# Moving the separable waves, the late units' high halves, a LayerNorm and two expert merges in a two-layer gated attention kernel

### What is the reference?

```python
# cross-attention with 16 heads and a relation of boxes
emb = box_relational_embedding(boxes)          # sin and cos of 100 * log-distances, 2 frequencies
g = relu(einsum('bnmd,hd->bhnm', emb, Wg) + bg)
a = q @ k^T / 8                                 # q from layernorm(x), k and v from ctx
mn = softmax(log(clip(g, 1e-6)) + a)
x = x + tanh(g_xattn[0]) * ((mn @ v) @ Wo.T + bo)
# feed-forward: self-attention across the batch rows (4 heads), LayerNorm,
# then 8 experts, top 1, capacity 512 tokens each
y1 = ln(z + mha(z)) * ln1_g + ln1_b             # z = layernorm(x)
h = einsum('ecd,edf->ecf', disp, w1) + b1       # no nonlinearity between w1 and w2
y = einsum('ecf,efd->ecd', h, w2) + b2
x = x + tanh(g_ffn[0]) * ln(y1 + gate * y[slot])
```

### Which lines change?

The separable waves of the next row are rounded behind the first pair of turns and no longer in front of it. GpSimd makes the high halves of the late units, which VectorE made. The next row's LayerNorm runs at tiles 20 to 32 in place of 12 to 25. Of the eight merges, that of expert 0 and half of that of expert 1 are done in the last steps of the self-attention, and the other half at the start of the routing; VectorE weighs w2 of these two experts beside tiles 16 to 19 of the self-attention, and expert 2 is loaded in its end. The merge of the second layer's weights comes after expert 2 in place of expert 1, in two parts. The diff, cut:

```diff
             def turn_pool(n, p):
-                if p == 0:
-                    pool.wait_ge(s["sep_rnd"], n + 1)
-                    pool.tensor_tensor(waves, waves, cin, ALU.subtract).then_inc(s["sep_r"])
                 for f in range(2): ...
+            def waves_pool(n):
+                pool.wait_ge(s["sep_rnd"], n + 1)
+                pool.tensor_tensor(waves, waves, cin, ALU.subtract).then_inc(s["sep_r"])
...
             def round_dve(n, p, f):
-                if p == 0 and f == 0:
-                    dve.wait_ge(s["clo"], n + 1)
-                    dve.wait_ge(s["sep_arg"], 2 * n + 2)
-                    dve.tensor_scalar(cin, waves, ROUND, -ROUND, ALU.add, ALU.add).then_inc(s["sep_rnd"])
                 dve.wait_ge(s["t"], 2 * k + f + 1)
                 if p == 0 and f == 1:
+                    dve.wait_ge(s["clo"], n + 1)
+                if p == 1 and f == 1:
                     dve.wait_ge(s["sep_r"], n + 1)
+            def waves_dve(n):                      # at tile 40; waves_pool at tile 41
+                dve.wait_ge(s["r"], 8 * n + 2)
+                dve.wait_ge(s["sep_arg"], 2 * n + 2)
+                dve.tensor_scalar(cin, waves, ROUND, -ROUND, ALU.add, ALU.add).then_inc(s["sep_rnd"])
...
             def tokens_dve(n, t):                  # LayerNorm of the next row
-                if t in (12, 14): ...              # statistics
-                if t == 16: ...
-                if t == 18: ...                    # root, three Newton steps
-                if t in (19, 20, 21): ...
-                if t in (24, 25): ...              # normal rows
+                if t in (20, 22): ...
+                if t == 24: ...
+                if t == 26: ...
+                if t in (27, 28, 29): ...
+                if t in (31, 32): ...
...
-            def beside_dve(n, t):
-                m, step = EARLY + (t - UNIT_AT - 2) // UNIT_STEP, (t - UNIT_AT - 2) % UNIT_STEP
-                if t >= UNIT_AT + 2 and m < 8 and step < 2:
-                    high_dve(n, m, (step,))
             def beside_pool(n, t):
                 if t >= UNIT_AT + 2 and m < 8 and step == 0:
-                    low_pool(n, m)
+                    pool.wait_ge(*stored(m - 1, n))
+                    for i, (src, name) in enumerate(((turns(m), "sin"), (cosine(m), "cos"))):
+                        k = 8 * n + 2 * (m - EARLY) + i + 1
+                        pool.wait_ge(s[name], 8 * n + m + 1)
+                        pool.tensor_copy(stage[:, home(m), 2 * i:2 * i + 2, 0, :], src).then_inc(s["hi_late"])
+                        pool.wait_ge(s["hi_late"], k)
+                        pool.tensor_tensor(stage[:, home(m), 2 * i:2 * i + 2, 1, :], src,
+                                           stage[:, home(m), 2 * i:2 * i + 2, 0, :], ALU.subtract).then_inc(s["lo"])
...
                 def mha_sp():
+                        if j == NB - 1:
+                            expert_sp(2)
                 def mha_pe():
+                        if N == NTT:
+                            merge_pe(F1, 0, 0)
                         beside(front_pe, back_pe, N)
+                        if N == NTT + 2:
+                            merge_pe(F1, 0, 1).then_inc(r["w12_mm"])
+                            merge_pe(F0, 1, 0)
                 def mha_dve():
+                        if 0 <= N - NTT // 2 < 4:
+                            x, k = divmod(N - NTT // 2, 2)
+                            weigh_dve(x, w12[:, E - 1, x, :], range(4 * k, 4 * k + 4))
...
                 def routing_sp():
-                    for x in range(2, E):
+                    for x in range(3, E):
                         expert_sp(x)               # waits for the merge and the weighing of expert x - 2
                 def routing_pe():
+                    merge_pe(bank[6], 1, 1).then_inc(r["w12_mm"])
                     ...                            # counts of the routing
-                    for x in range(E):
+                    bias_pe(0)
+                    bias_pe(1)
+                    for x in range(2, E):
                         ...                        # merge of expert x
-                        if x == 1:
+                        if x == 2:
                             layer1_pe()
+                        if x == 3:
+                            layer1_values_pe()
```

More of the change, by code:

```diff
@@ L394, in prepare_pool @@
                         turn_pool(n, p)
+                    if t >= FIRST and p == 1 and step == 1:
+                        waves_pool(n)
                 if t == 40 and n:
@@ L468, in prepare_dve @@
                     round_dve(n, p, step - 5)
+                if p == 1 and step == 0:
+                    waves_dve(n)
             def diagonal(eng, b, q, g):
@@ L500, in tokens_dve @@
                 root = Chain(s["ln_root"])
-                root.n = 12 * n + 3 * max(t - 18, 0)
-                if t in (12, 14):
+                root.n = 12 * n + 3 * max(t - 26, 0)
+                if t in (20, 22):
                     dve.wait_ge(s["xin_in"], 16 * (n + 1))
-                    for q in (t - 12, t - 11):
+                    for q in (t - 20, t - 19):
                         dve.bn_stats(lnstat[:, q, :], xin[:, q, :]).then_inc(s["ln_stat"])
-                if t == 16:
+                if t == 24:
                     for q in range(QB):
@@ L509, in tokens_dve @@
                         dve.bn_aggr(lnmv[:, q, :], lnstat[:, q, :]).then_inc(s["ln_aggr"])
-                if t == 18:
+                if t == 26:
                     dve.wait_ge(s["ln_aggr"], QB * (n + 1))
@@ L516, in tokens_dve @@
                     root.after(dve.tensor_scalar(bits, bits, -1.0, ROOT_BITS, ALU.mult, ALU.add))
-                if t in (19, 20, 21):
+                if t in (27, 28, 29):
                     dve.wait_ge(s["ln_root"], root.n)
@@ L523, in tokens_dve @@
                     root.after(dve.scalar_tensor_tensor(rstd, half, 1.5, rstd, ALU.add, ALU.mult))
-                if t in (24, 25):
+                if t in (31, 32):
                     dve.wait_ge(s["ln_root"], 12 * (n + 1))
-                    for q in (2 * t - 48, 2 * t - 47):
+                    for q in (2 * t - 62, 2 * t - 61):
                         dve.tensor_scalar(xin[:, q, :], xin[:, q, :], lnmv[:, q, 0:1], rstd[:, q:q + 1], ALU.subtract,
@@ L732, in high_dve @@
                 if m >= 2 and 0 in parts:
-                    dve.wait_ge(*stored(m - 2 if m < EARLY else m - 1, n))
+                    dve.wait_ge(*stored(m - 2, n))
                 for i in parts:
@@ L739, in low_dve @@
             def low_dve(n, m):
-                dve.wait_ge(s["hi"], 16 * n + 2 * m + 2)
+                dve.wait_ge(s["hi"], 8 * n + 2 * m + 2)
                 dve.tensor_tensor(stage[:, home(m), 2:4, 1, :], cosine(m), stage[:, home(m), 2:4, 0, :],
@@ L759, in beside_pool @@
                 if t >= UNIT_AT + 2 and m < 8 and step == 0:
-                    low_pool(n, m)
+                    pool.wait_ge(*stored(m - 1, n))
[4 more added lines that the diff above has]
+                        pool.wait_ge(s["hi_late"], k)
+                        pool.tensor_tensor(stage[:, home(m), 2 * i:2 * i + 2, 1, :], src, stage[:, home(m), 2 * i:2 * i + 2, 0, :],
+                                           ALU.subtract).then_inc(s["lo"])
             def between_dve(n):
@@ L1054, in batch_dve @@
                     if t < TILES:
-                        beside_dve(b, t)
                         tokens_dve(b + 1, t)
@@ L1093, in attention_dve @@
                     if p == 0:
-                        for t in range(NTILE * 2):
+                        waves_dve(0)
+                    if p == 0:
+                        for t in range(NTILE * 2 + 1):
                             tokens_dve(0, t)
@@ L1114, in attention_pool @@
                     turn_pool(0, p)
+                    if p == 0:
+                        waves_pool(0)
                 for n in range(B):
@@ L1221, in build @@
                             "yT lg_mm lg", "m_")
+                r = Signals(nc, mid, "wl_in even_in odd_in step gate_exp hot count_mm wl_sum merge_mm "
+                            "merged b1w w12_mm b12_mm w12_out b12_out send_at sent got_even got_odd got_tr got_ev made_mm made "
+                            "back_even back_odd pair list_tr list list_out list_in back_tr", "r_", m)
                 Se, So, Tp, Op, W0, W1, F0, F1 = bank
@@ L1232, in load_sp, with expert_sp, merge_pe, weigh_dve @@
                         sp.dma_start(zz[:, j % 4, t, :], strip(x1_dram, 4 * j + t)).then_inc(m[f"x_in{j % 4}"], 16)
+                def expert_sp(x):
+                    landed = r[("even_in", "odd_in")[x % 2]]
+                    sp.wait_ge(r["b1w"], FF // P * (x - 1))
+                    sp.wait_ge(r["w12_mm"], x - 1)
+                    for dst, src in ((w1e, "w1T"), (w2e, "w2")):
+                        sp.dma_start(dst[x % 2][:, :, :], o(src)[x].rearrange("(k p) d -> p k d", p=P)).then_inc(landed, 16)
```

(121 more changed lines are left out.)

7 lines of the change are left out of this document (2 added, 5 removed).

### Where does the old version spend its time?

The page is one execution under the profiler, slowest core; times in us unless marked ns, Lnnn a source line. Parts: engine busy times, 40 slices in busy tenths (PEclk is TensorE's granted clock), DMA queues, the critical chain, the costliest instruction groups (busy, mean ns, idle before and its releaser), DMA issues. The chain is left out here.

```text
span 2914.4 us, 60132 instructions
## 1 busy us (share of the span) xinstructions
PE 2576.5 (88%) x23772; PEld 1524.7 (52%) x23772; DVE 2193.6 (75%) x5630; ACT 1548.6 (53%) x2508; POOL 885.9 (30%) x631
## 2 busy tenths in 40 slices
PE   0999999998998999999899999988998684899996
PEld 0454554544554555555454554555666572566654
DVE  6888788788888878878778888855765535578776
ACT  4667577666765766766666676533333011343342
POOL 5433343433244243334343324201000404323100
PEclk8999999999999999999999999998997897999998
DMA  3550551343155055055034305306100554211100
GB/s 100 153 139 2 146 134 20 104 123 73 35 155 110 2 160 139 2 146 140 15 91 129 81 26 157 81 14 212 37 23 22 184 176 133 68 44 51 58 8 22
DMA packets 154329, 256.00 MB, mean 88 GB/s; under 512 B 26697, under 2 KB 99138, under 8 KB 145474
## 3 DMA queue, kind: packets, MB, share of 16 engines
q1 hardware_dynamic: 150978, 243.77, 30.3%
q0 software_dynamic: 3072, 8.39, 0.9%
HBM read 156.34 MB, written 95.79 MB: 87 GB/s over the span
## 5 line engine op out<-in xcount | busy, mean ns | idle before, releaser
L960 ACT ACTIVATE eb<-bank,small 128x512 f32<-128x512 f32 x512 | 352.8, 689 | 521.4 <-DVE eb L1013 519.1
L1013 DVE TENSOR_SCALAR_CACHE_REDUCE eb<-bank 128x512 f32<-128x512 f32 x512 | 351.1, 686 | 132.9 <-PE bank L882 118.7
L882 PE MATMUL bank<-kT,qbd 128*32 128x512 f16 x6144 | 429.3, 385 | 2.7 <-issue 2.7
L904 PE MATMUL bank<-feat,kron 128*128 128x512 f16 x1536 | 424.0, 386 | 0.0
L1022 DVE SCALAR_TENSOR_TENSOR pb<-bank,eb 128x512 f32<-128x512 f32 x512 | 350.4, 684 | 1.6 <-PE bank L916 1.6
L916 PE MATMUL bank<-ident,pb 128*128 128x128 f32 x2048 | 317.2, 278 | 25.2 <-DVE pb L1027 21.5
L1027 DVE TENSOR_SCALAR pb<-pb,small 128x512 f32<-128x512 f32 x512 | 324.6, 634 | 17.9
L916 PEld LDWEIGHTS bank<-ident,pb 128*128 128x128 f32 x2048 | 254.8, 143 | 143.8 <-DVE pb L1027 66.0
L972 ACT ACTIVATE ptT<-bank 128x512 f32<-128x512 f32 x512 | 304.8, 595 | 23.4 <-PE bank L916 23.4
L926 PE MATMUL bank<-ptT,vv 128*64 128x64 f32 x8192 | 270.8, 225 | 0.7 <-ACT ptT L972 0.7
L902 PE MATMUL bank<-sepB,sepA 128*128 128x512 f16 x512 | 201.8, 394 | 76.2 <-DVE pb L1022 73.0
(11 more groups left out here) (298 smaller groups left out, 4330.1 us busy)
## 6 DMA issues: line engine op xcount, KB each, us to landing
feat_scratch<-stage SPq DMA_DIRECT2D x64, 1024.0 KB, 6.2
feat<-feat_scratch SPq DMA_DIRECT2D x64, 1024.0 KB, 10.7
stage<-in_boxT SPq DMA_DIRECT2D x32, 256.0 KB, 11.6
w1e<-in_w1T SPq DMA_DIRECT2D x8, 1024.0 KB, 6.7
w2e<-in_w SPq DMA_DIRECT2D x8, 1024.0 KB, 9.9
stage<-in_boxT SPq DMA_DIRECT2D x32, 128.0 KB, 12.8
stage<-in_ctxT SPq DMA_DIRECT2D x8, 512.0 KB, 16.1
xin<-in_x SPq DMA_DIRECT2D x8, 512.0 KB, 11.3
```

The lines of the kernel that those rows point to most:

```text
L882: last = pe.matmul(Sb[t % 3][32 * i:32 * i + 32, :], qbd[:, g, x, i, j, :], kT[:, y, 4 * g + i, :], start=(x == y), stop=(x == 1))
L904: last = pe.matmul(G, kron[:, x, HT * g:HT * (g + 1), :].rearrange("p h i -> p (h i)"), feat[:, q % SLOTS, j, y, :], start=False, stop=(x ...
L960: act.activation(eb[:, t % 3, :], Sb[t % 3][:, :], ACT.Exp, bias=small[:, t % 3, 3:4], scale=LOWER).then_inc(s["exp"])
L1013: dve.tensor_scalar(eb[:, t % 3, :], Sb[t % 3][:, :], -LOWER, None, ALU.mult, ALU.min, accum_out=small[:, t % 3, 3:4]).then_inc(s["top"])
```

### What were the times without the change?

| | |
|---|---|
| time, median of three runs | 2912.57 us (2911.8 to 2917.98) |
| the profiled execution's own time | 2916.17 us |
| its span in the profile | 2914.4 us |
| TensorE (PE) busy | 2576.5 us, 88% |
| VectorE (DVE) busy | 2193.6 us, 75% |
| ScalarE (ACT) busy | 1548.6 us, 53% |
| GpSimd (POOL) busy | 885.9 us, 30% |
| mean granted TensorE clock | 0.953 |

### What was expected?

TensorE was taken to set the attention's pace, VectorE close behind, so only TensorE's idle time could be regained. 2912.6 us less 42 (attention) and 13 (routing) gave 2858 us, range 2836 to 2890.

### Did it help?

The edit saved 1.5% of the run time.

The changed kernel takes 2870.98 us (median of four runs, 2862.72 to 2874.88) against 2915.28 us before in the same comparison (2911.8 to 2918.25). The ratio is 0.9845, with a 95% interval of 0.9818 to 0.9871: 45 us less, between 38 and 53. The time lies in the predicted range (2836 to 2890) and 13 us above the predicted 2858. The profiled execution took 2862.72 us, the fastest of the four, so that its trace shows some 8 us less than the median.

What follows compares the result with a forecast made beforehand.

Steps and rivals of the forecast that it cites:

- The waves: Attention: rounding the separable waves three tiles later ends VectorE's 3.8 us a row wait for ScalarE; 3.5 us a row gained.
- The LayerNorm and the high halves: Attention: moving the LayerNorm eight tiles later and the late units' casts to GpSimd gains 2.5 us a row together.
- the late units' casts, once off VectorE, relieve TensorE: Attention: eight casts of 0.93 us, 7.5 us a row, and some of 37.8 us of store waits leave VectorE.
- The gain in TensorE's idle time: Attention: TensorE can only regain its idle time, 16.7 us of 264 us around one row.
- The routing: Two experts leave the load-to-load chain at about 10 us each, 20 us, less 7 us charged for the self-attention's weighing.
- The way to slower that was named: Attention: late boxes start ScalarE's logarithms 7 us late in seven rows, 49 us, giving about 2943 us; slower 0.09.

Runs made afterwards that it cites:

- the narrow weighing: The changed kernel with the sixteen weighing operations beside self-attention tiles 16 to 19 cut to 8 of 256 columns; 2861.65 us, ratio 0.9819.

### Why was the prediction right in direction and some 10 us too large?

The kernel became 45 us faster (ratio 0.9845, interval 0.9818 to 0.9871) where 55 were forecast, 42 in the attention and 13 in the routing. The main cause is that two stalls of VectorE beside the attention's tiles are gone, the wait for the separable waves' arguments and the LayerNorm's stretched products, 20 and 24 us when each is taken alone (0.9930 and 0.9918 of the time), and that two experts' merges left the routing's chain, 19 us alone (0.9933). These three add up to 64 us by the ratios; together, with the late units' casts left on VectorE, they gave 57 (2857.61 us, 0.9805), which the intervals, 6 to 7 us to either side of each of the three, don't tell apart from 64. The fourth part, those casts on GpSimd, takes some 11 of them back. A row below is one row of the batch, from its first tile to the next row's first.

That the sum came out so near is partly luck, since two misses offset each other: the attention gave some 25 us in place of 42, and the routing 19 in place of 13. The seven rows before the last took 1656.5 and 1646.5 us in two executions with the attention of before, 1627.1 and 1625.0 in two with the changed one, and the last row 1 us more. Measured in the same way against the mean of the first two, the waves alone took 18 us off the seven rows and the LayerNorm alone 18, together with the casts left on VectorE 34, and the casts on GpSimd give 9 of them back.

- **The waves, forecast 3.5 us a row: right within the noise.** With this part alone the median row fell from 235.8 to 232.2 us, and the time by 20 us (14 to 27) where 24.5 were counted, and TensorE's longest wait for VectorE's product in a row from 4.6 to 2.8 us, which is the LayerNorm's. Not all of the stall went, because the move has a price of its own. GpSimd's subtraction of the waves now runs beside a clip of VectorE for the next pair, and the clip, 0.48 us elsewhere, takes 2.24 us and ends 0.3 us behind GpSimd's subtraction. The timeline of the changed kernel (start, us, engine and line):

```profile
1160.89 2.52 POOL L385 TENSOR_TENSOR stage<-stage 128x1024 f32<-128x1024 f32 x1
```

```profile
1161.45 2.24 DVE L449 TENSOR_SCALAR stage<-stage,qscal 128x512 f32<-128x512 f32 x1
```

- **The LayerNorm and the high halves, forecast 2.5 us a row together: the LayerNorm's part is right, and the step that failed is that the late units' casts, once off VectorE, relieve TensorE.** The LayerNorm alone made rows 2.9 us shorter, and its products went from 1469 to 162 ns. The reason given for it is shown by the kernel before: a product of 128x4 took as long as GpSimd's subtraction that began 0.03 us ahead of it.

```profile
641.98 2.12 POOL L749 TENSOR_TENSOR stage<-stage 128x1024 f16<-128x1024 f32 x1 [2.87 <-DVE stage L737]
```

```profile
642.01 2.12 DVE L521 TENSOR_TENSOR lnroot<-lnroot 128x4 f32<-128x4 f32 x1
```

- The casts were a trade, not a relief. Beside the tiles they cost VectorE 5.5 us a row (eight of 0.69; the 0.93 us of the prediction is a mean that held the early ones), and of the 37.8 us of waits on stores all but 2 lay between the rows, where 32.5 stayed. On GpSimd they hold back VectorE's scalings, 39.3 us a row with the casts on VectorE and 43.9 with them on GpSimd. A scaling is what TensorE's transposes wait for, 2.4 us of a row with the casts on VectorE and 4.3 with them on GpSimd; a cast is waited for by GpSimd's subtraction (38.8 us of the row) and by a store, but by no matrix product in the row's waits. So rows are 1.3 us longer (232.0 for 230.7) and the last row, where nothing is prepared, 0.9 us (171.1 for 170.2). Alone in the kernel before the same part gained 7 to 17 us, since fewer of the LayerNorm's operations met GpSimd's work (its products took 423 ns, and TensorE's wait at these tiles fell from 4.3 to 2.4 us); the later LayerNorm had taken that gain already. The Trainium skill, in "SBUF — State Buffer", section "Who interferes with whom", has VectorE and GpSimd share one pair of ports that an instruction holds whole while the other waits; the products and clips that end with GpSimd's instruction agree. The Trainium skill's "Perfetto Trace Analysis", section "Optimizing Scalar/DVE Operations", says that moving work between these two might not help; the 1.3 us a row agree.
- **The gain in TensorE's idle time, forecast as the bound: it is most of the gain, and perhaps not the only one.** The seven rows in one trace before and one after (length, TensorE busy, and so on):

```profile
110.40:1766.90 1656.50, 1539.79 (x17865) 855.25 (x17865) 1374.44 (x3452) 1106.66 (x1596) 621.84 (x434) 0.98 0.36 92
```

```profile
109.00:1736.10 1627.10, 1533.15 (x17865) 851.28 (x17864) 1353.13 (x3396) 1103.94 (x1596) 681.16 (x490) 0.99 0.36 94
```

- Of the 29.4 us between them 22.8 are idle time of TensorE (116.7 and 94.0 us) and 6.6 are busy time. In two executions with the attention of before TensorE ran at 1.2 GHz for 54.6 and 37.5 us of seven rows, mostly behind the stalls at the LayerNorm's and the waves' tiles, and in two with the changed attention for 27.3 and 17.1 us. So a stall costs its idle time and then slower matrix products behind it; but the busy time of the two executions before differs by 6.4 us (1539.8 and 1533.4), so the size of this second part is not shown.
- **The routing, forecast 20 us saved for 7 paid: the saving was mis-sized, the price was nearly right.** With the merges alone the time fell by 19 us (14 to 25). From the send list to the last expert's result the four traces with the merges where they were take 127.3 us on average and the three with the merges moved 99.7: 27.5 us saved, 14 an expert where 10 were counted, although the two waits that the count began from, 7.7 us of merge and 5.3 of load, make 13.0 by themselves. The last expert load is issued 31 us after the send list, where it was 62. Up to the send list 8 us were paid (295.9 and 304.1 on average), and nearly all of it is the weighing: with that cut to 8 of 256 columns the send list comes after 296.3 us.
- The way to slower that was named, boxes loaded late behind GpSimd's units so that ScalarE starts the next row's logarithms late, did not come: in a row of the changed trace GpSimd waits 17.4 us for the boxes (14.3 before, and 17.4 with the LayerNorm alone moved), but ScalarE waits for nothing but VectorE's minima, and VectorE 17.6 us for TensorE's scores and 0.5 for ScalarE's turns.

### What carries over to other kernels?

Before work is moved from VectorE to GpSimd, ask who waits for each side: here 5.5 us of casts for which TensorE did not wait were bought off with 4.6 us of longer scalings for which it did. When two parts of a change remove the same stall, try each alone and each left out: the high halves gained 12 us alone and cost some 11 us in company. A wait in a list of totals counts only where it lies; most of the store waits that were credited to the tiles lay between the rows. And a stage should be read in more than one execution: two traces put the price of the moved merges at 12.6 us, seven at 8.

### What was not expected of the hardware?

A tiny instruction can be as long as its neighbour's: a VectorE product of 128x4 took 2.12 us beside a GpSimd instruction of 2.12 us and 0.16 us without one. TensorE's granted clock fell to its lower level, 1.2 GHz, in or right behind the waves' stall of 4 to 4.8 us in every row of the four kernels that keep it, and at times behind idle gaps that were shorter. Behind 1.5 and 2.8 us at tiles 19 and 20 it fell in six of seven rows before, but in three of seven in the kernel with the merges alone, which has the same attention. Behind 2.3 us at tile 41 it fell in six of seven rows of the changed kernel, in four of seven with the narrow weighing and in four without the high halves, and in one of seven with only the waves moved. What decides between these rows stays open; kernels with the same attention differ, so the attention's code alone does not.
